# Paged attention: the cached values of a batch loaded page by page through SyncE instead of by GpSimd's indirect gathers

**Profiler page.** One profiled execution on the slowest core, in us unless ns is written; L12 is line 12 of the kernel. 1 busy time (PEld: TensorE's weight loads), 2 busy tenths in 40 slices (PEclk: granted clock), 3 DMA queues, 4 the chain that ended last, 5 costly groups with the idle time before them and its releaser, 6 DMA issues. The chain is left out here.

```text
span 1585.5 us, 27172 instructions
## 1 busy us (share of the span) xinstructions
PE 1538.0 (97%) x8798; PEld 1294.8 (82%) x8798; DVE 888.3 (56%) x2349; ACT 725.8 (46%) x1850; POOL 452.9 (29%) x836
## 2 busy tenths in 40 slices
PE   7799999899899999999899999999999999999999
PEld 6577777544688888888699999999999999978887
DVE  4211111341566666773678887888888888742333
ACT  3212111100344444773466666666666666642332
POOL 1100000000233333321555555555555545200000
PEclk9899999999899999999899999999999999999999
DMA  4300020100465666556555555555555555673431
GB/s 163 90 26 26 26 84 0 31 27 20 141 192 159 192 185 204 155 183 245 189 189 190 189 189 188 187 190 190 193 192 190 193 188 197 229 254 114 149 107 54
DMA packets 168974, 234.29 MB, mean 148 GB/s; under 512 B 21051, under 2 KB 111323, under 8 KB 167708
## 3 DMA queue, kind: packets, MB, share of 16 engines
q1 hardware_dynamic: 149740, 164.69, 32.4%
q0 software_dynamic: 18432, 67.12, 12.3%
q10 hardware_dynamic: 688, 1.07, 0.2%
HBM read 174.10 MB, written 58.72 MB: 147 GB/s over the span
## 5 line engine op out<-in xcount | busy, mean ns | idle before, releaser
L1394 PE MATMUL pS<-kg,qb 128*128 128x288 f32 (+1 forms) x1024 | 280.8, 397 | 7.2 <-PEq L742 4.7
L1287 ACT ACTIVATE pr<-pr,nmax 128x544 f32<-128x544 f32 x256 | 191.7, 749 | 209.3 <-DVE nmax L1344 209.3
L1417 PEld LDWEIGHTS pO<-pT,vg 128*128 128x128 f32 x2048 | 268.6, 192 | 13.3 <-ACT pT L1296 0.3
L1417 PE MATMUL pO<-pT,vg 128*128 128x128 f32 x2048 | 269.9, 275 | 0.1
L1344 DVE CUSTOM_DVE_ANT_0 pr<-pS,mask,rstd_b 128x544 f32<-128x544 f32 x256 | 200.6, 784 | 73.8 <-PE pS L1394 69.5
L1113 POOL COPY kg<-kc 128x256 f32 x512 | 189.4, 421 | 121.0 <-PE pS L1394 87.2
L1394 PEld LDWEIGHTS pS<-kg,qb 128*128 128x128 f32 x1024 | 176.0, 192 | 37.6 <-issue 5.8
L1403 PE MATMUL pP<-ident,pr 128*128 128x128 f32 x1024 | 160.6, 280 | 0.3 <-DVE pTn L1365 0.3
L1023 POOL TENSOR_TENSOR rr<-kg 128x512 f32<-128x512 f32 x80 | 103.3, 1291 | 199.0 <-DVE kg L979 199.0
L1095 PE MATMUL pp<-wTh_q,xh 128*128 (+1 forms) x384 | 158.4, 413 | 1.4 <-DVE wTl_q L921 1.4
L1097 PE MATMUL pp<-wTh_q,xl 128*128 (+1 forms) x384 | 151.2, 394 | 0.0
(11 more groups left out here) (182 smaller groups left out, 2620.0 us busy)
## 6 DMA issues: line engine op xcount, KB each, us to landing
q_s<-qvo SPq DMA_DIRECT2D x64, 256.0 KB, 2.4
qb<-q_s SPq DMA_DIRECT2D x64, 256.0 KB, 3.2
o_s<-oo SPq DMA_DIRECT2D x32, 512.0 KB, 5.1
vn<-v_s SPq DMA_DIRECT2D x192, 64.0 KB, 2.6
on<-in_L_cond_Wo_dram SPq DMA_DIRECT2D x16, 512.0 KB, 4.8
wo_s<-wo SPq DMA_DIRECT2D x16, 512.0 KB, 3.6
kn<-in_L_cond_k_cache_dram SPq DMA_DIRECT2D x16, 512.0 KB, 4.3
v_s<-qvo SPq DMA_DIRECT2D x16, 512.0 KB, 3.0
```

The source lines that it names most:

```text
L1287: nc.scalar.activation(pr[:, k % 4, 0:NKEY], pr[:, k % 4, 0:NKEY], ACT.Exp, bias=nmax[:, i:i + 1], scale=-1.0, accum_out=total[:, i:i + 1] ...
L1394: mm = nc.tensor.matmul(pS_keys[:, keys], qb[h // HH][:, h % HH, :], kg[m % 2][:, first_page:end_page, h, :], start=True, stop=True)
L1417: nc.tensor.matmul(out, vg[m % 2][:, c, HD * h:HD * (h + 1)], pT[:, i, P * c:P * (c + 1)], start=(c == 0), stop=False)
```

**Timings so far.**

- median of 3 runs: 1587.46 us (1585.23 to 1588.31)
- the profiled execution: 1587.23 us, its span 1585.5 us
- TensorE busy: 1538.0 us, 97% of the span
- VectorE, ScalarE, GpSimd busy: 56%, 46%, 29% of the span
- GpSimd's gathers, L1256: 128, busy 124.4 us, 972 ns each
- queue of the gathers: 67.12 MB, 12.3% of the 16 DMA engines' span
- queue of the other transfers: 164.69 MB, 32.4%
- the attention's products with values, L1417: first at 774.2 us, last at 1395.5 us

**Reference program.**

```python
L = NPP * PSIZE                                  # 16 pages x 32 tokens = 512
kc = k_cache[block_table].reshape(bsz, L, HK, D)
vc = v_cache[block_table].reshape(bsz, L, HK, D)
k_all = jnp.concatenate([kc, k], axis=1)         # cached keys, then the 32 new ones
v_all = jnp.concatenate([vc, v], axis=1)
...
scores = jnp.einsum('bqhd,bkhd->bhqk', q, k_all) * SCALE
scores = jnp.where(valid[:, None, None, :], scores, -1e+30)
probs = jax.nn.softmax(scores, axis=-1)
o = jnp.einsum('bhqk,bkhd->bqhd', probs, v_all)
return jnp.einsum('bse,de->bsd', o.reshape(bsz, seqlen, HQ * D), Wo)
```

**Patch.** GpSimd's gathers and the row numbers that they used go, with the instructions that worked the numbers out. SyncE reads the 16 page numbers of a batch into registers and starts 16 transfers of 32 rows of 4 KB, each with its address from a register. In SyncE's order these stand behind the store of the previous batch's outputs; the first half of the next batch's queries, which stood ahead of the second half of the new values, now stands behind the 16 transfers. `v_pages` is the value cache by pages.

```diff
-                for n in range(BT):
-                    nc.gpsimd.iota(prow[PSIZE * n:PSIZE * (n + 1), :], pattern=[[0, 1]], base=0, channel_multiplier=1)\
-                        .then_inc(prow_done, 1)
-                pool.wait_ge(prow_done, BT)
...
-        V_LOADS = 16 * KC
+        V_LOADS = 16 * NPP
...
+                def load_v(b, i):
+
+                    numbers = sp.bass.values_load_multi_w_load_instructions(
+                        ptab[0:1, NPP * b:NPP * (b + 1)], engines=[mybir.EngineType.SP], min_val=0, max_val=PAGES - 1,
+                        skip_runtime_bounds_check_because="the table holds numbers of pages")[1]
+                    ge(sp, pv_done, HK * (b - 1))
+                    for n in range(NPP):
+                        at = PSIZE * (n % BT)
+                        sp.dma_start(vg[i][at:at + PSIZE, n // BT, :],
+                                     io["v_pages"][bass.ds(numbers[n], 1)].rearrange("g s x -> (g s) x"))\
+                            .then_inc(v_full[i], 16)
+
+                load_v(0, 0)
 
                 def body(j, odd, more):
                     for m in range(BT):
@@ -1228,10 +1218,12 @@
                         load_vn(b, 0)
                         if more or m < BT - 1:
                             load_new_keys(b + 1, (m + 1) % 2)
-                            load_q(b + 1, 0)
                         load_vn(b, 1)
                         if m > 0 or not first(j):
                             store_o(b - 1, (m + 1) % 2)
+                        if more or m < BT - 1:
+                            load_v(b + 1, (m + 1) % 2)
+                            load_q(b + 1, 0)
...
-                def load_v(b, i):
-
-                    ge(pool, pv_done, HK * (b - 1))
-                    nc.gpsimd.tensor_copy(row[:, i, :], v_at[:, bass.ds(b * KC, KC)]).then_inc(row_done, 1)
-                    pool.wait_ge(row_done, b + 1)
-                    nc.gpsimd.sem_inc(row_seen, 1)
-                    for c in range(KC):
-                        pool.indirect_dma_start(out=vg[i][:, c, :], out_offset=None, in_=io["v_rows"],
-                                                in_offset=bass.IndirectOffsetOnAxis(ap=row[:, i, c:c + 1], axis=0))\
-                            .then_inc(v_full[i], 16)
...
                     for m in range(1, BT + 1 if more else BT):
                         gather_keys(BT * j + m, m % 2)
-                        load_v(BT * j + m, m % 2)
-
-                load_v(0, 0)
+
                 tiles(pool, body)
```

More of the change, by code:

```diff
@@ L680, in qkv @@
         table = sb("table", [P, B * NPP], I32)
-        prow = sb("prow_c", [P, 1], I32)
-        prowf = sb("prowf_c", [P, 1])
         NP = 2
@@ L703, in qkv @@
         table_full = sem("table_full")
-        prow_done, prowf_done, at_done = sem("prow_done"), sem("prowf_done"), sem("at_done")
         qs_done = [sem(f"qs_done{i}") for i in range(2)]
@@ L962, in body @@
                 def body(g, kind):
-                    if isinstance(g, int) and g == GQK:
-                        v_rows()
                     z = 0 if kind == "q" else 1
@@ L1134, in attend @@
         pages = sb("pages", [1, 2, NPP], I32)
-        row = sb("row", [P, 2, KC], I32)
         seqf = sb("seqf", [P, B])
@@ L1159, in attend @@
         vn_full = [sem(f"vn_full{i}") for i in range(2)]
-        row_done, row_seen = sem("row_done"), sem("row_seen")
         s_done, max_done, exp_done, norm_done = sem("s_done"), sem("max_done"), sem("exp_done"), sem("norm_done")
@@ L1552, in build @@
                   x=x.rearrange("b s h -> (b s) h"), out=out.rearrange("b s h -> (b s) h"),
-                  k_rows=k_cache.rearrange("g s h d -> (g s) (h d)"), v_rows=v_cache.rearrange("g s h d -> (g s) (h d)"))
+                  k_rows=k_cache.rearrange("g s h d -> (g s) (h d)"), v_pages=v_cache.rearrange("g s h d -> g s (h d)"))
         freq = nc.inline_tensor(inv_freq, name="inv_freq")
```

**Predicted.** TensorE bounds the attention; queries behind SyncE's store, register loads and sixteen transfers come 4.1 us late in each of 31 batches, 127 us. With 20 us for a lower clock, 1587 + 127 + 20 gives 1734 us, range 1670 to 1810.

**Outcome.** Slower: a run takes 16.0% more time than it did.

The changed kernel takes 1839.6 us (median; 1837.16 to 1848.48), against 1587.08 us before: 1.160 times as long, 95% interval 1.156 to 1.1645, or 252 us more. It is slower, as forecast, but outside the range of 1670 to 1810 us.

A forecast was written before the change was run, and what follows sets the result against it.

The forecast's parts named there:

- sixteen issues: On SyncE, ahead of the queries' load: sixteen page transfers issue in 6.7 us, plus 0.8 for address arithmetic on registers.
- first scores to store of outputs: Attention batch: first scores at 1018.24, store of outputs at 1029.38, so 11.14 us as in the kernel before.
- store's issue and register loads: On SyncE, ahead of the pages: the store's issue takes 0.34 us and the register loads 1.42 us.
- queries from issue to first scores: Load of the next batch's first half of queries lands 3.2 us after its issue on SyncE.
- whole batch: Attention batch: 19.54 us before the change, plus 4.1 us of late queries; the chain's terms give 23.60 us.
- What bounds the stage: Attention: TensorE is the limit, busy 389.66 of 390 us at a granted clock of 1.00.
- The work that left GpSimd: Gathers and row numbers on GpSimd are off TensorE's path; removing them returns about nothing.
- That the queries come late once per batch: Next batch's first scores: queries land 4.1 us late in each of 31 batches, 127 us in all.
- The cost of one issue: SyncE's page transfers: 0.42 us per issue, plus some 0.05 us of address arithmetic on registers.
- The clock: TensorE behind idle stretches of 4 us: lower clock may cost 2 us a batch, about 60 us; a third counted, 20.
- The landing of the queries: Load of queries on SyncE: lands 3.2 us after its issue.
- The strongest case against: SyncE loads registers in a few tenths, issues a page in under 0.3 us; queries in time, 1587 us; same 0.04.

**Why the prediction had the mechanism right and the size too small.**

The main cause: SyncE issues in order, and the change puts register loads and sixteen issues ahead of the load of queries that the next batch's first scores need. With this one load put back to its old place, and the pages still on SyncE, the kernel took 1595.2 us instead of 1839.6, against 1587 before. The move of that load alone, without the sixteen issues, took 1587.6 us.

The prediction summed a chain: store of outputs, register loads, sixteen issues, landing of the queries, then 1734 us. Each term, in the mean of 30 batches of the changed kernel's trace, each measured from its row to the next (27.90 - 19.54 = 8.36 us over 31 batches would be 259 us; the first wait was shorter):

| step of the chain | predicted us | measured us | too small by, us |
|---|---|---|---|
| first scores to store of outputs | 11.14 | 13.34 | 2.20 |
| store's issue and register loads | 0.34 + 1.42 | 2.16 | 0.40 |
| sixteen issues | 6.7 + 0.8 | 8.59 | 1.09 |
| queries from issue to first scores | 3.2 | 3.80 | 0.60 |
| whole batch | 23.60 | 27.90 | 4.30 |

- **What bounds the stage** was right: TensorE, without a gap before. The work that left GpSimd returned nothing that can be seen.
- **That the queries come late once per batch** was right. TensorE's wait for them is 184.4 us in 32 waits, 31 of them ahead of a batch's first scores.
- **The cost of one issue** was taken from three transfers with fixed addresses (0.42 us each) plus an estimate of 0.05 us for the address that no row supported. The issue itself takes 0.316 us, but two pages' issues start 0.50 us apart in the median, with register instructions between them. The shortest series, from the first page's issue to that of the queries, took 7.88 us; the mean is 8.59, since single issues took up to 1.6 us. With register loads of 1.8 instead of 1.42 us, and queries that needed 3.8 instead of 3.2 us, 2.09 us per batch were missing, some 65 us over 31 batches, 34 of them by the issues.
- **The clock** was the single term that failed most. The prediction charged 2 us per batch to a lower clock but counted a third of that, 20 us. Behind each of the 30 waits of 5.0 to 7.4 us the first scores took 2.18 us instead of 1.08, the granted clock of the stage was 0.87, and the store, which starts the next chain, came 2.20 us later. Over 31 batches that is 68 us, worked out from the rows, so 48 us were missing. With the 65 us above this makes 113; 106 us were missing in the measured time, where the first batches were shorter. With the wait partly filled by matmuls that nothing reads, the clock stayed at 0.99 and the kernel took 1792.6 us: 47 us come back though the order of loads was the same. So the full price belonged in the sum, and the trace of before showed it already: a clock of 0.58 over the 12 us from 761 us on, and at their start, behind a gap of 4.66 us, first scores of 2.15 us:

```profile
761.50 2.15 PE L1394 MATMUL pS<-kg,qb 128*128 128x288 f32 x4 [4.66 <-PEq L742]
```

- The Trainium skill, "TensorE: Matmul & The Clock Gate", section "HAM oscillation — how this bites in real kernels", describes a kernel in which a wait for a transfer at each tile lets the next tile start at the low clock, every time. This trace agrees: one wait per batch, and in 30 of 31 batches scores of 2.18 instead of 1.08 us behind it.
- **The landing of the queries.** The 3.2 us of the sum is the median over both halves of the queries. By the landings in the traces, the first halves alone took 2.6 us in the median before and 3.7 after, when 2 MB of pages were issued just ahead on the same queue. Pages are not needed for that: with this load moved right behind the store of outputs, and the gathers left with GpSimd, it took 5.4 us. The Trainium skill, "DMA: Bandwidth & Descriptors", section "Two DMAs through the same engine are not ordered", says that descriptors in one queue of a DMA engine start in order. The longer landings, 3.7 and 5.4 us instead of 2.6, fit that, but no run here took the queries to another queue.
- **The strongest case against**, that a page goes out in under 0.3 us and the queries land in time, did not come about: two pages' issues never started less than 0.50 us apart, and the register loads took 1.8 us.

What stays open: why single issues of a page take up to 1.6 us, and why one load of queries near the end took 8 us to issue when the queries were put back, and 5 us before the change. The 8 us that stay in that run lie at the two ends of the attention: that load made TensorE wait 5.4 us, with first scores of 2.18 us behind the wait, and at the stage's start, where the first pages are issued ahead of a load of queries, it waited 1.1 us.

**What to carry to other kernels.**

On an engine that issues in order, write down for each transfer when it can go out, when it is needed and what stands ahead of it; move long series behind the transfers that are needed first. Price an issue with its address from a register by the distance between two of them (0.50 us here), not by the width of one (0.316 us). Where TensorE waits for the same thing in every round, and for as long as here (5 to 7 us), charge the lower clock in full, and follow it around the loop: what it delays can be the start of the next wait. With the load of queries put into the middle of the pages the waits were 0.7 to 3.5 us, and busy TensorE was only 22.8 us above the kernel before, instead of 71.3.

**What the runs showed of the hardware.**

- With the wait gone, the pages through SyncE cost no time per batch, but the DMA engines were busier with them. With the queries back in place SyncE's queue took 48.7% of the 16 engines' 1594.6 us, 777 us; before, it took 32.4% of 1585.5, 514 us, and the gathers' own queue 12.3%, 195 us. By this difference of totals the same 67 MB cost about 263 us of the engines' time in 512 transfers of 128 KB, instead of 195; what of it is other transfers of that queue going slower is not separated.
- More work on TensorE made the kernel faster: 44 matmul instructions per batch that nothing reads, 5.1 us of them, lowered the changed kernel's time by 47 us.
